# Row maxima of attention scores from bf16 copies of keys and queries, as pairs of 64-row products

## The edit

Two new tiles `k_bf` and `q_bf` hold bf16 copies of `k_hi` and `q_hi`, written by ScalarE. The maxima products read these in place of `kab` and `qa`: a head is one half of the 128 rows, so two heads of the same query tile make two 64-row products, one into each bank of `MX`. The tiles are taken in the order head 0, head 1 of each query tile, and each such pair is issued together, behind both maxima of the pair before. The products no longer wait for the placement by DMA; that wait moves to `scores_a`. On VectorE `low_queries` now stands in front of `refine_inverse`. The tokens of the residual addition are loaded into `x_in`, in place of `x_res`. `log_sum` is gone: the logarithm is written to `inv_sum`.

```diff
--- before.py
+++ after.py
@@ -171,17 +171,17 @@
         k_lo = sb("k_lo", [P, S], F32R)
         q_hi = sb("q_hi", [P, S], F32R)
         q_lo = sb("q_lo", [P, S], F32R)
+        k_bf = sb("k_bf", [P, 2, S], BF16)
+        q_bf = sb("q_bf", [P, 2, S], BF16)
         row_max = sb("row_max", [P, NT, DK + NT])
         half_sum = sb("half_sum", [P, 2 * S])
         key_sum = sb("key_sum", [P, 2, S])
         sums = sb("sums", [P, S])
-        log_sum = sb("log_sum", [P, S])
         inv_sum = sb("inv_sum", [P, S])
         residue = sb("residue", [P, S])
         minus_ones = sb("minus_ones", [P, DK])
         x_in = sb("x_in", [P, NT, D])
         xn = sb("xn", [P, NT, D])
-        x_res = sb("x_res", [P, NT, D])
         mean_var = sb("mean_var", [P, B * NT, 2])
         rstd = sb("rstd", [P, B * NT])
         nmr = sb("nmr", [P, B * NT])
@@ -218,7 +218,7 @@
         far_lo = kab[0:H, 1].rearrange("p a b s -> p (a b s)")
         flip_sb = residue[:, 0:P]
         flip_bf = inv_sum.bitcast(BF16)[:, 0:P]
-        stats1 = log_sum[:, 0:6 * B * NT].rearrange("p (t s) -> p t s", s=6)
+        stats1 = sums[:, 0:6 * B * NT].rearrange("p (t s) -> p t s", s=6)
         lines_bf = x_out[0:H].rearrange("p t d -> p (t d)").bitcast(BF16)[:, 0:N1]
 
 
@@ -236,7 +236,7 @@
         in_route = sem("in_route"); route_ready = sem("route_ready"); gate_stored = sem("gate_stored")
         r_stats = sem("r_stats"); r_aggr = sem("r_aggr"); r_log = sem("r_log"); r_root = sem("r_root")
         r_chain = sem("r_chain"); r_norm = sem("r_norm"); r_refined = sem("r_refined"); r_xt = sem("r_xt"); r_mod = sem("r_mod")
-        r_gate = sem("r_gate"); r_score = sem("r_score"); r_best = sem("r_best"); r_max = sem("r_max"); r_index = sem("r_index"); r_taken = sem("r_taken")
+        r_gate = sem("r_gate"); r_score = sem("r_score"); r_best = sem("r_best"); r_top = sem("r_top"); r_taken = sem("r_taken")
         r_back = sem("r_back"); r_ext = sem("r_ext"); r_rank = sem("r_rank"); r_place = sem("r_place")
         ext_free = sem("ext_free"); ext_ready = sem("ext_ready"); r_found = sem("r_found")
 
@@ -271,6 +271,7 @@
         a0_placed = stream_sem("a0_placed", 64 * NP)
         a1_placed = stream_sem("a1_placed", 64 * NP)
         b_placed = stream_sem("b_placed", 64 * NP)
+        bf_ready = stream_sem("bf_ready", 2 * NP)
         mx_mm = stream_sem("mx_mm", 8 * NP)
         mx_found = stream_sem("mx_found", 8 * NP)
         max_t_mm = stream_sem("max_t_mm", NP)
@@ -522,12 +523,18 @@
                 def load_x(b):
 
                     sp.wait_ge(xn_ready, at(b, 1, 0))
+                    if b >= 2:
+                        sp.wait_ge(x1_ready, at(b - 2, 1, 1))
                     sp.dma_start(x_in[:, :, :], x[bass.ds(b, 1)].rearrange("o (t p) d -> p (o t) d", p=P)
                                  ).then_inc(x_landed, 16)
 
                 def load_residual(b):
-                    sp.wait_ge(x1_ready, at(b, 1, 0))
-                    sp.dma_start(x_res[:, :, :], x[bass.ds(b, 1)].rearrange("o (t p) d -> p (o t) d", p=P)
+
+                    if b + 1 < B:
+                        sp.wait_ge(xn_ready, at(b + 1, 1, 1))
+                    else:
+                        sp.wait_ge(x1_ready, at(b - 1, 1, 1))
+                    sp.dma_start(x_in[:, :, :], x[bass.ds(b, 1)].rearrange("o (t p) d -> p (o t) d", p=P)
                                  ).then_inc(xr_landed, 16)
 
                 def store_x1(b):
@@ -538,7 +545,6 @@
                 def slot(b, p):
                     place_pair(b, p + 2)
 
-                load_residual(0)
                 place_pair(0, 0)
                 load_x(1)
                 place_pair(0, 1)
@@ -551,19 +557,18 @@
                         slot(b + nb, p)
                         if (nb, p) == (1, 1):
                             store_x1(b)
-                            load_residual(b + 1)
-
-                            following = (b + 2) % B
-                            sp.wait_ge(xn_ready, at(b, 1, 2))
-                            sp.dma_start(x_in[:, :, :],
-                                         x[bass.ds(following, 1)].rearrange("o (t p) d -> p (o t) d", p=P)
-                                         ).then_inc(x_landed, 16)
+                            if b + 2 < B:
+                                load_x(b + 2)
+                            else:
+                                load_residual(B - 1)
+                        elif (nb, p) == (0, 4):
+                            load_residual(b)
                 for p in LAST:
                     if p + 2 < NP:
                         slot(B - 1, p)
                 store_x1(B - 1)
                 sp.wait_ge(x1_stored, at(B, 16, 0))
-                sp.wait_ge(x_landed, at(B, 16, 16))
+                sp.wait_ge(x_landed, at(B - 1, 16, 16))
 
             @block.gpsimd
             def _(pool):
@@ -718,6 +723,17 @@
                     act.wait_ge(kq_mm, at(b, 2 * NP, 2 * p + 2))
                     nc.scalar.activation(q_hi[:, :], MISC, ACT.Copy, scale=0.5).then_inc(q_hi_ready, 1)
 
+                def rounded_keys(b, p):
+
+                    act.wait_ge(mx_mm, at(b, 8 * NP, 8 * (p - 1)))
+                    act.wait_ge(k_hi_ready, at(b, NP, p + 1))
+                    nc.scalar.activation(k_bf[:, p % 2, :], raw(k_hi[:, :]), ACT.Copy).then_inc(bf_ready, 1)
+
+                def rounded_queries(b, p):
+
+                    act.wait_ge(q_hi_ready, at(b, NP, p + 1))
+                    nc.scalar.activation(q_bf[:, p % 2, :], raw(q_hi[:, :]), ACT.Copy).then_inc(bf_ready, 1)
+
                 def exponentials(b, p, u):
                     h, kt = u // 2, 2 * (u % 2)
                     act.wait_ge(banded, at(b, 4 * NP, 4 * p + u + 1))
@@ -738,13 +754,12 @@
                 def log_sums(b, p):
 
                     act.wait_ge(sums_copied, at(b, NP, p + 1))
-                    act.wait_ge(inv_ready, at(b, NP, p))
-                    nc.scalar.activation(log_sum[:, :], sums[:, :], ACT.Ln, scale=-1.0).then_inc(log_ready, 1)
+                    act.wait_ge(inv_refined, at(b, NP, p))
+                    nc.scalar.activation(inv_sum[:, :], sums[:, :], ACT.Ln, scale=-1.0).then_inc(log_ready, 1)
 
                 def inverse_sums(b, p):
                     act.wait_ge(log_ready, at(b, NP, p + 1))
-                    act.wait_ge(inv_refined, at(b, NP, p))
-                    nc.scalar.activation(inv_sum[:, :], log_sum[:, :], ACT.Exp, scale=-1.0).then_inc(inv_ready, 1)
+                    nc.scalar.activation(inv_sum[:, :], inv_sum[:, :], ACT.Exp, scale=-1.0).then_inc(inv_ready, 1)
 
                 def copy_max_row(b, p, h):
                     act.wait_ge(b_placed, at(b, 64 * NP, 64 * (p + 1)))
@@ -783,6 +798,8 @@
                 def slot(b, p, outputs=True, ahead=True, project=True, prior=True, following=True):
                     copy_max_row(b, p, 0)
                     copy_max_row(b, p, 1)
+                    if ahead:
+                        rounded_queries(b, p + 1)
                     if p == 6 and project:
                         high_tokens(b + 1)
                     if p == 5 and b >= 1:
@@ -806,6 +823,7 @@
                         inverse_sums(b, p - 1)
                     exponentials(b, p, 3)
                     if project:
+                        rounded_keys(b, p + 2)
                         high_queries(b, p + 2)
                     if p == 0:
                         values(b)
@@ -813,6 +831,8 @@
                 high_tokens(0)
                 high_keys(0, 0)
                 high_queries(0, 0)
+                rounded_keys(0, 0)
+                rounded_queries(0, 0)
 
                 for n in range(2 * H):
                     act.wait_ge(qk_flip, n + 1)
@@ -820,6 +840,7 @@
                         bias_qk[:, n // 2, n % 2 * T1W // 2:(n % 2 + 1) * T1W // 2],
                         ps[:, 4 + n % 2, 0:T1W // 2], ACT.Copy).then_inc(qk_done, 1)
                 high_keys(0, 1)
+                rounded_keys(0, 1)
                 high_queries(0, 1)
                 for p in FIRST:
                     slot(0, p, outputs=p > 0, prior=False)
@@ -879,7 +900,7 @@
                 def row_maxima(b, p, tiles):
 
                     for i in tiles:
-                        h, t = i // NT, i % NT
+                        h, t = i % 2, i // 2
                         if i == 0:
                             dve.wait_ge(max_t_mm, at(b, NP, p))
                         dve.wait_ge(mx_mm, at(b, 8 * NP, 8 * p + i + 1))
@@ -928,7 +949,7 @@
 
                     dve.wait_ge(xm_ready, at(b, 1, 1))
                     dve.wait_ge(xr_landed, at(b, 16, 16))
-                    nc.vector.tensor_tensor(x_out[:, :, :], x_out[:, :, :], x_res[:, :, :],
+                    nc.vector.tensor_tensor(x_out[:, :, :], x_out[:, :, :], x_in[:, :, :],
                                             ALU.add).then_inc(x1_ready, 1)
                     dve.wait_ge(x1_ready, at(b, 1, 1))
                     for t in range(NT):
@@ -960,16 +981,16 @@
```

(41 more changed lines are left out.)

## The computation

```python
# x: (8, 512, 128); H = 16 heads of DK = 64; 8 experts of width 352
h = _layernorm(x) * (1 + ca) + sa                      # ca, sa, ga ... from silu(c) @ wmod
q, k, v = (h @ Wq), (h @ Wk), (h @ Wv)                 # each (8, 512, 16, 64)
scores = jnp.einsum('bqhd,bkhd->bhqk', q, k) * (1 / sqrt(16)) + rel_bias[buckets]
attn = jax.nn.softmax(scores, axis=-1)
x = x + ga * (jnp.einsum('bhqk,bkhd->bqhd', attn, v).reshape(b, s, H * DK) @ Wo)
h = _layernorm(x) * (1 + cb) + sb
topk_scores, topk_idx = jax.lax.top_k(h @ Wg.T, 2)
y = (silu(h @ W1[e]) * (h @ W2[e])) @ W3[e]            # for each expert e
x = x + gb * sum over the two chosen experts of score * y
```

## Baseline

| | before |
|---|---|
| median of 3 runs | 1319.75 us (1318.97 to 1323.99) |
| profiled execution, its own time | 1317.17 us |
| span of the profiled execution | 1315.4 us |
| mean granted TensorE clock | 0.961 of full speed |
| TensorE (PE) busy | 1204.9 us, 92% |
| VectorE (DVE) busy | 961.3 us, 73% |
| GpSimd (POOL) busy | 745.7 us, 57% |
| TensorE weight load (PEld) busy | 711.4 us, 54% |
| ScalarE (ACT) busy | 663.4 us, 50% |

### Its profile

One profiled execution on the slowest core, in us unless ns is written; L12 is line 12 of the kernel. 1 busy time (PEld: TensorE's weight loads), 2 busy tenths in 40 slices (PEclk: granted clock), 3 DMA queues, 4 the chain that ended last, 5 costly groups with the idle time before them and its releaser, 6 DMA issues. The chain is left out here.

```text
span 1315.4 us, 19972 instructions
## 1 busy us (share of the span) xinstructions
PE 1204.9 (92%) x5620; PEld 711.4 (54%) x5620; DVE 961.3 (73%) x2539; ACT 663.4 (50%) x1081; POOL 745.7 (57%) x596
## 2 busy tenths in 40 slices
PE   4779999999999999999999999999999983899791
PEld 1355446444644464446545554555464532899791
DVE  5577885988588858985897788678859856566365
ACT  3526564655555545655555455645546542444340
POOL 1025664667586757675777566766667674344241
PEclk9689999999999999999999999999999996899896
DMA  7734544555275436454555454454445515422226
GB/s 196 242 86 107 119 106 91 122 122 117 68 162 114 103 87 145 99 131 93 120 121 127 97 122 106 110 127 100 110 98 131 121 30 194 126 62 66 58 62 202
DMA packets 112386, 151.23 MB, mean 115 GB/s; under 512 B 16668, under 2 KB 56492, under 8 KB 112200
## 3 DMA queue, kind: packets, MB, share of 16 engines
q1 hardware_dynamic: 107960, 141.04, 44.9%
q0 software_dynamic: 4320, 8.92, 2.1%
HBM read 35.12 MB, written 15.08 MB: 38 GB/s over the span
## 5 line engine op out<-in xcount | busy, mean ns | idle before, releaser
L585 POOL TENSOR_TENSOR half_sum<-probs 128x1024 f32<-128x1024 f32 x128 | 304.4, 2378 | 233.1 <-ACT probs L730 225.5
L888 DVE CUSTOM_DVE_ANT_0 ps<-ps,bias_qk 128x512 f32<-128x512 f32 x512 | 349.5, 705 | 69.4 <-PE ps L1140 58.7
L730 ACT ACTIVATE probs<-ps 128x1024 f32<-128x1024 f32 x256 | 257.2, 1022 | 82.5 <-DVE ps L899 78.0
L1214 PE MATMUL ps<-probs,v_sb 128*64 128x512 f32 x1024 | 275.1, 617 | 3.9 <-DVE o_sb L915 3.9
L899 DVE TENSOR_TENSOR ps<-ps,bias_kq 128x218 f32<-128x218 f32 (+1 forms) x512 | 196.8, 436 | 100.1 <-PE ps L1197 99.8
L590 POOL TENSOR_TENSOR key_sum<-half_sum 128x512 f32<-128x512 f32 x128 | 185.8, 1452 | 54.2 <-PE ps L1234 44.7
L1140 PE MATMUL ps<-kab,qa 128*128 128x512 f32 x512 | 211.2, 452 | 1.8 <-DVE row_max L888 1.4
L1140 PEld LDWEIGHTS ps<-kab,qa 128*128 128x128 f32 x512 | 91.5, 188 | 222.5 <-DVE row_max L888 109.4
L1185 PE MATMUL ps<-qa,kab 128*128 128x512 f32 x512 | 160.7, 415 | 3.8 <-ACT probs L730 3.2
L1197 PE MATMUL ps<-qb,kab 128*128 128x512 f32 x512 | 153.8, 402 | 0.0
L1519 POOL DMA_INDIRECT y_dram<-y_sb,rows x71 | 68.0, 958 | 99.9 <-ACT y_sb L1560 99.9
(11 more groups left out here) (229 smaller groups left out, 1828.3 us busy)
## 6 DMA issues: line engine op xcount, KB each, us to landing
kab<-k_hi SPq DMA_DIRECT2D x128, 256.0 KB
qa<-q_hi SPq DMA_DIRECT2D x256, 128.0 KB
kab<-k_lo SPq DMA_DIRECT2D x128, 128.0 KB
qb<-q_lo SPq DMA_DIRECT2D x128, 128.0 KB
rows<-rows_dram SPq DMA_DIRECT2D x71, 65.0 KB
y_in<-y_dram SPq DMA_DIRECT2D x8, 512.0 KB, 4.5
bias_qk<-line_bf_dram SPq DMA_DIRECT2D x1, 3584.0 KB, 14.5
w_raw<-w SPq DMA_DIRECT2D x8, 352.0 KB, 5.6
```

The lines of the kernel that those rows point to most:

```text
L585: nc.gpsimd.tensor_tensor(half_sum[:, :], pr[:, 0:2, :].rearrange("p t s -> p (t s)"), pr[:, 2:4, :].rearrange("p t s -> p (t s)"), ALU.ad ...
L730: nc.scalar.activation(probs[:, p % 2, h, kt:kt + 2, :], ST[:, kt:kt + 2, :], ACT.Exp).then_inc(p_ready, 1)
L888: nc.vector.tensor_tensor_reduce(out=MX[:, i % 2, :], in0=MX[:, i % 2, :], in1=bias_qk[:, (2 * p + h) % H, off:off + S], scale=1.0, scalar ...
L1214: ins = nc.tensor.matmul(PV[rows(h), :], v_sb[:, kt, n * DK:(n + 1) * DK], probs[:, p % 2, h, kt, :], start=kt == 0, stop=kt == NT - 1)
```

## Measured

Faster: a run takes 3.2% less time than it did.

| | before | after |
|---|---|---|
| median of 4 runs | 1319.36 us (1318.15 to 1323.99) | 1277.82 us (1276.43 to 1278.58) |
| ratio | | 0.9678, interval 0.9653 to 0.9702 |
| span of the profiled execution | 1315.4 us | 1276.7 us |
| TensorE busy | 1204.9 us | 1146.6 us |
| VectorE busy | 961.3 us | 931.5 us |

The account below looks back on a forecast made before the run. TensorE was taken to bound the attention stage, VectorE close behind. Of 70 us saved over 64 pairs, 60% (about 42 us) would arrive, all else zero: 1320 minus 42 makes 1278 us, range 1250 to 1308.

Parts of the forecast that it names:

- the main term: Attention stage, TensorE: the two halves of a couple stream together, saving 1.1 us per pair of heads, 70 us in all.
- TensorE bounds the attention stage: Attention stage, 505 to 640 us: TensorE busy for 133.24 of 135 us, VectorE close behind with 107.53.
- The saving on TensorE: Maxima products per pair: 2.8 us before, 1.7 if couples stream together; 70 us saved over 64 pairs, 41 if not.
- The share that arrives: Attention stage: 60% of the 70 us saved, about 42 us, arrives; VectorE becomes the next limit and couples wait for both tiles.
- Low queries ahead of the refinement: VectorE order: releases TensorE and the placement up to 1410 ns earlier, but VectorE may idle for q_hi; counted as zero.
- The way to no gain: Attention stage: halves do not stream together, lost bank alternation and scaling behind the refinement put VectorE in the lead: about 1322 us.
- The copies on ScalarE: Two added copies per pair on ScalarE, about 0.6 us each, fall into its waiting gaps and cost nothing.
- The shared residual buffer: Loads of the tokens for the residual addition: only loads move, and they have slack; no size given.

Follow-up runs that it names:

- the first four experiments: Kernel before, low queries first: 1332.72 us. Kernel after with that order undone: 1296.24 us; couples on the same rows: 1346.71 us; half the couples taken apart: 1347.22 us.

## Review

### Why the prediction was right in its sum, and where its terms were not

The prediction was 1278 us in 1250 to 1308, by 1.1 us saved on TensorE in each of 64 pairs, of which 60% would arrive. Measured were 1277.82 us after 1319.36. The mechanism of the main term, two products that stream together on an engine that bounds the stage, was right. That the sum came out within 1 us was luck: the saving and the share of it that arrives were both off, in opposite directions, and a term counted as zero is worth 18.4 us.

1. **TensorE bounds the attention stage: right.** It was busy for 133.2 of 135 us before and 130.6 after, and one sequence fell from 126.0 to 119.9 us. The main cause of the gain is that the two 64-row products of a couple stream together: a couple takes 0.32 us. When both were made to use the same 64 rows, so that they had to take turns, it took 0.53 us, and the kernel 1346.7 us, 27.8 us slower than before the change. With the old order of VectorE's work, everything else of the change gives 22.7 us (1296.2 against 1318.9 us); the new order gives the other 18.4 us, and only with the cheaper couples, as point 4 tells. The Trainium skill (TensorE: Matmul & The Clock Gate, Part 3: Packing small matmuls) says that products on different row groups of the array run concurrently; these runs agree, 0.32 against 0.53 us.

2. **The saving on TensorE: mis-sized.** The prediction took 0.43 us for every single 128-row product before, and the same for a couple after: 2.8 us per pair less 1.7, 70 us in all. But a single took 0.43 us only in front of the products with the values, and 0.34 us elsewhere, and a couple takes 0.32 us. Over four sequences of each trace the eight tiles cost 2.63 us per pair before and 1.33 us after. That is 1.30 us saved per pair, 83 us in all.

3. **The share that arrives: 60% assumed, 50% found (41.5 of 83 us), and partly for another reason.** The prediction put the loss down to VectorE as the next limit and to couples that wait for both tiles before them; the latter cost TensorE only 1.5 us in 600. Of the 1.30 us per pair, 0.29 went to other work of TensorE itself: a projection product behind a couple takes 0.33 us to the next start, its successors 0.23 us. Another 0.25 us are new waits, most of them for the exponentials (11.9 us in 600, where the list before had none). Behind those stands VectorE, as forecast, but only in two slots of each sequence, where ScalarE waited for it before it could compute them; TensorE is still busy for 97% of the stage. Of the 41.5 us that the prediction let VectorE wait for the maxima products, 34.9 us were for them.

4. **Low queries ahead of the refinement, counted as zero: wrong.** In the changed kernel this order is worth 18.4 us (1296.2 us without it). Alone in the kernel before it costs 13.8 us (1332.7 us). The prediction named both sides of it, the earlier release of TensorE and VectorE's wait for `q_hi`, but took the 1410 ns of the refinement for its own length. About half of it was a wait. The refinement reads two SBUF operands and was held up by a GpSimd addition that was under way; alone it takes 0.7 us. In the changed kernel it falls just at the end of one addition and goes ahead of the next (797 ns on average); with the old order it takes 1658 ns. In both kernels it ends 0.55 us after the addition that it met, so its length is set by when it begins. When one of its inputs came from PSUM, it took 677 to 687 ns, and the kernel before with the new order went from 1332.7 to 1310.7 us, the changed kernel with the old order from 1296.2 to 1276.6 us. So in the changed kernel the stall is what the order is about: without it the old order is as fast as the full change. In the kernel before it is not so simple. There the refinement is held up in either order (1410 and 1445 ns), and the new order also lets VectorE idle 0.57 us per pair for `q_hi`; with both, the exponentials come late and TensorE waits 12.6 us in 600 for them. Without the stall that wait fell to 5.0 us, and the same order gained 9.3 us. What the old order would take there without the stall was not measured. The Trainium skill (SBUF — State Buffer, SBUF: two separate sides) describes the pair of ports that VectorE shares with GpSimd as an exclusive lock: a VectorE instruction with two SBUF inputs, or a GpSimd instruction that reads SBUF, has it for the whole instruction when it starts first, and the other one waits; the traces agree, 0.68 us with one such input and 1.48 us with two in the same kernel.

5. **The way to no gain: named, but priced too low.** "The halves do not stream together" was put at 1322 us, and at 41 us of saved TensorE time in the sum. Forced on the kernel, it gave 1346.7 us: the refinement lost its gap (1627 ns), and four couples of 0.53 us, 2.2 us per pair by its trace, save 0.4 us against the 2.6 us before, while TensorE's other work cost 0.53 us more and its waits 0.35 us more.

6. **The copies on ScalarE cost nothing: consistent with the trace, not tested.** They take 613 and 631 ns; ScalarE still sits idle before `q_hi` for 34.3 us in 600, waiting for the projection, where it was 75.9 us, and before the exponentials that TensorE waited for, ScalarE was waiting for VectorE and not busy with a copy. The shared residual buffer was not tried alone either, nor was the freedom from the placement by DMA: in the kernel before TensorE's products had no wait for it on the list from 400 to 1000 us, and the weight loads 3.2 us.

### What to carry to other kernels

Two products that contract over 64 rows should stand on different halves of the array and next to each other, each into its own PSUM bank; taken apart, each cost as much as the couple. The duration of a VectorE instruction with two SBUF inputs is not its cost: look at what GpSimd runs at that moment before pricing it, and where it is held up, moving one input to PSUM, or the instruction into a gap, can be worth more than the reordering of the work around it. In a pipeline that repeats 64 times, a shift of a few tenths of a microsecond can put such an instruction into a gap or out of it in every round, so a part of a change measured alone (13.8 us slower) need not have the sign that it has within the whole (18.4 us faster).

### What the runs showed of the hardware

- The same refinement on 128x512 float32 took 677 ns with one input in PSUM, and 797, 1410, 1445 or 1658 ns on average with both in SBUF, by when it met GpSimd's additions. The GpSimd addition that lost took 1.60 to 1.63 us in place of 1.27 to 1.29.
- Two 64-row bf16 products of 512 columns on different halves: 0.32 us from start to next start; on the same half: 0.53 us; one alone: 0.32 us.
- A 128-row fp32r product of 512 columns on the whole array took 0.23 us to the next start in a row of its like, 0.33 us directly behind such a couple, and 0.32 us in front of a product on 128 rows and 64 columns.
- In the two kernels and in the first four experiments, 63 of the 64 refinements began during a GpSimd addition. Each ended 0.55 us after that addition did, whether it had begun 0.15 or 1 us ahead of its end; the one that met no addition took 0.69 us.
